# Input chunks divided between two load queues, and 44 transposes instead of 22 at the head of TensorE

**Trace summary.** One profiled execution on the slowest core, in us unless ns is written; L12 is line 12 of the kernel. 1 busy time (PEld: TensorE's weight loads), 2 busy tenths in 40 slices (PEclk: granted clock), 3 DMA queues, 4 the chain that ended last, 5 costly groups with the idle time before them and its releaser, 6 DMA issues.

```text
span 79.7 us, 1074 instructions; the slowest of 8 cores (76.2 to 79.7 us)
## 1 busy us (share of the span) xinstructions
PE 68.4 (86%) x337; PEld 48.7 (61%) x337; DVE 61.4 (77%) x185; ACT 41.5 (52%) x90; POOL 23.4 (29%) x30
## 2 busy tenths in 40 slices
PE   2992099999999999978997999999899999999700
PEld 2990067444644565767993444555699999899600
DVE  0005999975989989998857156999999999997970
ACT  0510179893610626898342699897944464346100
POOL 4000555786008321000020200835999000000230
PEclk9999955555999999999999999999999999999995
DMA  0899999999999400000000000000000000000011
GB/s 14 206 269 306 326 339 327 304 316 313 241 316 278 167 4 0 8 4 0 0 0 0 0 0 0 0 0 0 0 8 0 0 0 0 0 0 4 0 33 33
DMA packets 3485, 7.60 MB, mean 95 GB/s; under 512 B 404, under 2 KB 920, under 8 KB 3352
## 3 DMA queue, kind: packets, MB, share of 16 engines
q1 hardware_dynamic: 2776, 6.10, 25.5%
q10 hardware_dynamic: 704, 1.44, 5.8%
HBM read 7.41 MB, written 0.13 MB: 95 GB/s over the span
## 4 chain that ended last, share of the span: by engine, by line
PE 58%; DVE 21%; DMA 8%; ACT 6%; issue 2%; POOLq 1%; POOL 1%; DVEq 0%; ACTq 0%
PE R L1123 9%; PE R L1062 9%; DMA X<-in_x 8%; PE HH L1113 7%; DVE st L504 4%; PE R L944 3%; PE YY L1062 2%; PE HH L1024 2%; PE R L974 2%; PE R L979 2%; PE R L949 2%; PE HH L1062 2%; PE YY L949 2%; PE HH L949 2%; DVE mv L515 2%
## 5 line engine op out<-in xcount | busy, mean ns | idle before, releaser
L301 POOL TENSOR_TENSOR PRT<-KCS 128x1024 f32<-128x1024 f32 x4 | 9.4, 2368 | 7.8 <-DVE KCS L756 7.8
L1123 PEld LDWEIGHTS R<-W,hT 128*128 128x128 f32 x64 | 8.9, 191 | 0.9 <-ACT hT L471 0.4
L1123 PE MATMUL R<-W,hT 128*128 128x128 f32 x64 | 9.3, 276 | 0.0
L504 DVE BATCH_NORM_STATS2 st<-X 128x6 f32<-128x128 f32 x16 | 3.7, 277 | 6.8 <-DMA X<-in_x 6.8
L331 ACT ACTIVATE XN_ROPE<-X,nmr,rstd 128x128 f32<-128x128 f32 x14 | 5.9, 482 | 5.9 <-DVE nmr L525 5.9
L471 ACT ACTIVATE hT<-HH,B 128x256 f32<-128x256 f32 x14 | 6.2, 477 | 4.4 <-PE HH L1113 2.5
L1113 PE MATMUL HH<-x1T,W 128*128 128x256 f32 x28 | 8.2, 385 | 0.3 <-ACT hT L471 0.3
L1062 PE MATMUL R<-WB,x1T 128*128 128x512 f32 x16 | 7.5, 597 | 0.5 <-ACT x1T L412 0.5
L944 PE MATMUL R<-ident,XN_ROPE 128*128 128x128 f32 x16 | 4.5, 409 | 3.7 <-DVE XN_ROPE L528 3.6
L268 POOL TENSOR_TENSOR rstd<-ve,minus_half 128x4 f32<-128x4 f32 x4 | 4.3, 1066 | 9.6 <-DVE ve L520 9.6
L944 PEld LDWEIGHTS R<-ident,XN_ROPE 128*128 128x128 f32 x16 | 2.9, 197 | 6.6 <-DVE XN_ROPE L528 3.9
(11 more groups left out here) (224 smaller groups left out, 159.3 us busy)
## 6 DMA issues: line engine op xcount, KB each, us to landing
WB<-in_w_qkvb SPq DMA_DIRECT2D x1, 1546.0 KB, 15.5
W<-in_w SPq DMA_DIRECT2D x1, 1024.0 KB, 18.2
X<-in_x SPq DMA_DIRECT2D x2, 256.0 KB, 6.5
X<-in_x ACTq DMA_DIRECT2D x2, 256.0 KB, 6.7
XN_ROPE<-in_rope SPq DMA_DIRECT2D x1, 512.0 KB, 11.6
XN_ROPE<-in_rope ACTq DMA_DIRECT2D x1, 512.0 KB, 12.0
WO<-in_w_o SPq DMA_DIRECT2D x1, 512.0 KB, 18.3
WGU<-in_w_gate_up SPq DMA_DIRECT2D x1, 384.0 KB, 8.6
```

The costliest lines, as they stand in the source:

```text
L301: gp.tensor_tensor(PD[:, n, :], F[:, f0, :], F[:, f1, :], ALU.mult).then_inc(prod_ready, 1)
L504: return v.bn_stats(st[:, col, :], X[:, col // 2, col % 2, :])
L1123: last = mm(y, hT[:, f % 8, t * P:(t + 1) * P], W2[:, f, :], start=f == ex * FT, stop=f == (ex + 1) * FT - 1)
```

**Timings so far.**

- time, median of 3 runs: 81.8 us (81.66 to 82.62)
- the profiled execution: 81.48 us
- its span, slowest core (core 5): 79.7 us, mean granted clock 0.924
- its shortest span (core 3): 76.2 us, mean granted clock 0.998
- the other six cores: 76.8 to 78.8 us, clock 0.919 to 0.956
- busy share of core 5: TensorE, VectorE, ScalarE, GpSimd: 86%, 77%, 52%, 29%

**Computes.**

```python
x = L0_attn_x                      # (2, 1024, 128)
xn = _layernorm(x, axis=-1)
s = _L0_attn_ref(xn, wq, wk, wv, wo)
g = _silu(_L0_ffn_ref(xn, w_gate, w_up, w_down))
x = x + s * g
xn = _layernorm(x, axis=-1)
s = _L1_attn_ref(xn, w_qkvb, w_o, ln_g, ln_b)
g = _silu(_L1_ffn_ref(xn, Wr, br, W1, b1, W2, b2))
x = x + s * g

def _L0_attn_ref(x, wq, wk, wv, wo):
    ...
    q = apply_rope(q)
    k = apply_rope(k)
    w = softmax(einsum('bqh,bkh->bqk', q, k) / scale)
    out = einsum('bqk,bkh->bqh', w, v)
    return einsum('bsh,dh->bsd', out, wo)
```

**Modification.** All four x chunks are divided by partitions: rows 0 to 63 go on SyncE's queue, rows 64 to 127 on ScalarE's queue. The first half of the rope table, until now on SyncE's queue alone, is divided in the same way. The waits count both halves (32 instead of 16). TensorE makes 44 identity transposes at its head, not 22.

```diff
+        LOW, HIGH = slice(0, P // 2), slice(P // 2, P)
+
+        def load_x(queue, n, rows):
+            queue.dma_start(X[rows, 2 * n:2 * n + 2, :, :], x[rows, 2 * n:2 * n + 2, :, :]).then_inc(x_in[n], 16)
+
+        def load_rope(queue, rows):
+            queue.dma_start(ROPE[rows, :, 0:HALF], rope[rows, :, 0:HALF]).then_inc(rope_in[0], 16)
+
         @block.sync
         def _(sp):
-            for n in (0, 2):
-                sp.dma_start(X[:, 2 * n:2 * n + 2, :, :], x[:, 2 * n:2 * n + 2, :, :]).then_inc(x_in[n], 16)
+            for n in range(CHUNKS):
+                load_x(sp, n, LOW)
             sp.dma_start(WGU_ALL[:, :].rearrange("p (n c k) -> p n c k", n=2, c=3), w_gate_up).then_inc(wgu_in, 16)
-            sp.dma_start(ROPE[:, :, 0:HALF], rope[:, :, 0:HALF]).then_inc(rope_in[0], 16)
+            load_rope(sp, LOW)
             sp.dma_start(WD[:, :], w_down).then_inc(wd_in, 16)
...
         @block.scalar
         def _(act):
             sc = nc.scalar
-            for n in (1, 3):
-                act.dma_start(X[:, 2 * n:2 * n + 2, :, :], x[:, 2 * n:2 * n + 2, :, :]).then_inc(x_in[n], 16)
+            for n in range(CHUNKS):
+                load_x(act, n, HIGH)
             act.dma_start(WA[:, :, :], w_attn0).then_inc(wa_in, 16)
+            load_rope(act, HIGH)
             act.dma_start(ROPE[:, :, HALF:SEQ], rope[:, :, HALF:SEQ]).then_inc(rope_in[1], 16)
...
             def statistics(n):
-                dve.wait_ge(x_in[n], 16)
+                dve.wait_ge(x_in[n], 32)
...
-            dve.wait_ge(x_in[2], 16)
+            dve.wait_ge(x_in[2], 32)
...
-            dve.wait_ge(rope_in[0], 16)
+            dve.wait_ge(rope_in[0], 32)
...
-                dve.wait_ge(rope_in[n // 2], 16)
+                dve.wait_ge(rope_in[n // 2], (32, 16)[n // 2])
...
-            for _ in range(22):
+            for _ in range(44):
                 tr(YY[:, 512:512 + P], ident[:, :], ident[:, :])
```

**Predicted.** TensorE bounds 0 to 29 us, its clock setting the pace. Core 3's 76.2 plus 1.8 delay and 0.2 spread gives 78.2, 1.5 under 79.7; off 81.8, about 80.3, with slack 80.2 us, range 79.2 to 81.4.

**After the run.** New time over old: 1.0195, so slower.

The kernel became slower: 83.24 us (median of 20 runs) against 82.52 us for the kernel before, run on the same chips. The ratio is 1.0195, with a 95% interval from 1.016 to 1.023. Some executions, of either kernel, were disturbed; ratios leave them out and medians hold all runs, which is why the two medians lie only 0.9% apart.

The account below looks back on a forecast made before the run.

Parts of the forecast that it names:

- The step that failed: Kernel head: 44 transposes at 0.22 us each, from 1.5 us, hold TensorE until 11.2 us, so earlier x is off the path.
- the dry stretch: Early part: TensorE runs dry after the 22 head transposes; expected to go on every core with the change.
- the sum: From 11.2 us: transposes 0.9, copy 0.60, query products 1.71, to 14.4; 1.8 us later than core 3's 12.61.
- the low clock: Core 5, slices from 10 to 20 us: TensorE's clock at 0.5 (1.2 GHz); expected to go on every core.
- The earlier x: First x chunk, landed at 6.8 us on core 5: split brings it and VectorE's statistics perhaps 1.5 us forward.
- Full clock: Query products behind chunk 0's copy: 1.71 us at full clock; core 3's mean clock 0.998 read as 2.4 GHz throughout.
- all behind the gate products is a fixed length: After the last gate product: cores 3 and 5 both need the same 50.4 us for the rest.
- The way I named to the other side: Early part: clock falls all the same, for instance at copies behind the transposes; start at 11.2, not 10.2, costs 1 us: 82.8.

**Why the prediction was wrong.**

I forecast 80.2 us (79.2 to 81.4), faster by nearly 2%. It became slower by 1.95%, at 83.24 us.

**The main cause.** The first half of the rope table was divided by partitions between the two queues. With it loaded whole again on SyncE's queue, and all else of the change kept, the time fell from 1.0195 to 0.998 of before (0.991 to 1.004). The way it costs time is the load of the attention weights WA, which TensorE's list needs right behind the first transposes. With the table divided, the traffic from 8 to 12 us was 268 GB/s instead of 334, WA landed at 13.4 us instead of 12.3 on the mean of the cores (11.2 before the change), and TensorE stood idle for it. TensorE used WA 1.14 us later, and the mean span was 1.18 us longer. That the cause is the division by partitions, and not one more load on ScalarE's queue, is shown by the traffic alone: with the table divided into cosines and sines, each over 128 partitions, and all else of the change kept, it was 325 GB/s and WA landed at 12.2 us, but the four times of that kernel are inconclusive. That the divided table costs time without x divided beside it isn't shown.

Another 1.0 us of the delay in WA's use has to do with x: WA was issued behind four x loads of about 0.6 us each instead of two of 0.4, at 3.5 us instead of 1.7. This part cost nothing in the time, since with x alone divided the way from WA to the end was 1.1 us shorter than before. WA alone is not the whole story either: issued ahead of two of the four x loads, it was used at 10.2 us, but then a chunk of x landed at 13.0 us on the slowest core and the ratio was 1.029 (1.019 to 1.040).

By the Trainium skill, page "SBUF — State Buffer", sections "Door 1: The DMA port swizzle" and "Can I just issue two DMAs to hit both halves?", a load to partitions 0 to 63 reaches only 8 of SBUF's 16 DMA ports, one to 64 to 127 the other 8, and two such loads at once brought 6% over one, as they serialize. The runs agree in direction: with all loads over 128 partitions, but as many and as large on each queue, the traffic was 323 GB/s and the ratio 1.005 (1.000 to 1.010). No run here shows a port, and that this is the mechanism is argued only.

**The step that failed** is that 44 transposes would hold TensorE until 11.2 us, that its real work would follow them without a wait, and that the dry stretch would so go on every core. The wait for WA was put at nothing. The step has three errors:

- The chain of core 3 before, the one I built the sum on, began with the load of WA, 8.4 us long (start, length, what):

```profile
1.65 8.41 DMA WA<-in_w_attn
10.06 0.04 issue
10.11 0.80 PE YY L953 x2
```

I took that core's later part as the model and never asked what released its start. In the kernel before, TensorE already waited for WA on six of eight cores, 0.2 to 3.9 us. On core 1 (us in total, times, longest):

```profile
PE YY L953 <- DMA WA<-in_w_attn: 3.9, 1, 3.9
```

- After the change every core waits for it, 2.2 to 4.3 us, where I had put no wait at all. On core 5:

```profile
PE YY L962 <- DMA WA<-in_w_attn: 4.3, 1, 4.3
```

- The transposes ended at 9.1 us on the mean and not at 11.2. I multiplied 0.22 us by 44; from about 6 us on they took 0.1 us each.

**The clock.** I expected the low clock to go. It grew shorter (mean granted clock 0.949 before, 0.973 after, over all cores), but fell on seven of eight cores, since the dry stretch had only moved behind the transposes. With 44 transposes and undivided loads the mean clock was even 0.982, and the ratio was 1.007 (0.999 to 1.016): the transposes buy nothing that can be measured. On the slowest core of that kernel TensorE then waited for x. So the step from a higher granted clock to a shorter time failed there too.

**The earlier x.** I gave it 1.5 us, from the row of core 5. There the first statistics started at 4.9 us instead of 6.85, but on the mean of the cores at 5.2 instead of 5.7.

**Full clock.** I took 1.71 us for the four query products as the full-clock figure, since core 3 had a mean granted clock of 0.998, which I read as full speed throughout. It wasn't. On core 4 after the change one such product takes 379 ns, where on core 3 before it took 634:

```profile
L965 PE MATMUL HH<-XNT,WA x4: 379/379/382, 12.5 to 13.1; 128*128 128x256 f32 x4
```

```profile
L956 PE MATMUL HH<-XNT,WA x4: 634/634/634, 10.7 to 12.0; 128*128 128x256 f32 x4
```

The windows of core 3 before show a granted clock of 1.00 from 10 to 12 us all the same. So the sum was built on a core that was itself at the low pace there, and of the 3.5 us by which its gate products ended ahead of core 5's, 1.1 us was an earlier start of the product with WA (10.1 against 11.2 us).

**What held.** That all behind the gate products is a fixed length did: on core 3 after the change the gate products of the chain ended at 28.9 us of 79.2, 50.3 us before the end, and on the same core before at 25.8 of 76.2, 50.4 us. The way I named to the other side, 82.8 us, came near the measured time partly by luck. The clock did fall all the same, but the 1 us was to come from the transposes, which cost nothing, and not from a load.

**What to carry to other kernels.**

Before dividing a load to bring one tile sooner, list every load that an engine's program order needs in the same stretch, and ask when each is issued and lands: here the tile that mattered was the one behind those divided. If a load is divided between queues, do it along a free dimension or by chunk, and keep all 128 partitions in each load, which here took away the loss but brought no gain (ratios 0.997 and 1.005); then look at the GB/s of the stretch and not at the share of DMA time, which was 1.0 either way. Work put at an engine's head to keep its clock up was worth nothing here, as the real work behind it still had to wait for data.

**What the runs showed of the hardware that was not expected.**

- Loads of x with 64 partitions were slower to issue though half as large: about 0.58 us (128 KB, 64 partitions) against 0.40 us (256 KB, 128 partitions) on SyncE's queue, and the loads issued just behind them, which had not been changed, took 0.6 us instead of 0.45. Why is open.
- Eleven kernels fall in two groups by the traffic from 8 to 12 us. With the rope table divided by partitions it was 263 to 292 GB/s, without 323 to 362, at a DMA share near 1 in both. These are means of eight cores in one execution each, and single cores scatter widely: 163 to 401 GB/s from 10 to 12 us in the kernel with every load over 128 partitions.
- The granted clock doesn't show TensorE's pace at the start. On core 0 after the change it is 1.00 from 4 to 6 us, with 11 transposes in 2 us, and 1.00 from 6 to 8 us, with 21. The Trainium skill, page "TensorE: Matmul & The Clock Gate", section "What's actually happening", says that the engine is throttled by default and activity releases it; the doubling of the pace agrees, and the recorded clock of 1.00 before it doesn't.
